# Scores of two wide cross attentions from rounded parts and rests instead of float32

### What is the reference?

```python
def xattn(x, context, w_q, w_kv, w_out, b_out):        # 16 heads of 64; B=4, S=512, SK=64, D=256
    xn = layernorm(x)                                   # layer 0: a second layernorm, gamma, beta
    q = (xn @ w_q).reshape(B, S, 16, 64)
    k, v = split(context @ w_kv)
    scores = einsum('bqhd,bkhd->bhqk', q * 64 ** -0.5, k)   # layer 2: masked
    out = einsum('bhqk,bkhd->bqhd', softmax(scores), v)
    return out.reshape(B, S, 1024) @ w_out + b_out      # layer 0: times tanh(gate)
```

### Which lines change?

A is kept as a rounded part (type fp32r, in st.A) and a rest (st.AL), and x as xh and xl, as other stages already do. The scores are three matmuls of rounded operands, xh A + xh AL + xl A, in place of one of float32. ScalarE reads each fold twice, into st.A and into a float32 buffer st.raw of two places; GpSimd subtracts the one from the other into st.AL. For x ScalarE writes a float32 copy and a rounded one, two places for four batches, and GpSimd subtracts them into xl. GpSimd's order is, in layer 0, four folded keys, all 1/std, the rests of x; in layer 2 all 1/std, four folded keys, the rests of x; the folded keys of later batches come after these.

```diff
@@ -251,7 +251,7 @@
                         dve.tensor_scalar(n.own.X2[:, BT * b + i, :], n.src[:, BT * b + i, :], mv[:, bass.ds(b * BT + i, 1), 0], rstd[:, 1, bass.ds(b * BT + i, 1)],
                                           ALU.subtract, ALU.mult).then_inc(sg("x2_kept"), 1)
 
-        def norm_pool(pool, n):
+        def norm_rstd(pool, n):
             sg = n.sig
             steps = NORM_STEPS[n.kind]
             go = InOrder(pool, *sg.at("rstd_steps", 0))
@@ -274,9 +274,14 @@
                 else:
                     pool.tensor_tensor(rstd[:, 0, k], var[:, 2, k], mhalf[:, k], ALU.pow).then_inc(sg("rstd_ready"), 1)
                 assert go.n == steps * (b + 1), go.n
-            if not n.split:
-                return
-
+
+        def norm_pool(pool, n):
+            norm_rstd(pool, n)
+            if n.split:
+                norm_low(pool, n)
+
+        def norm_low(pool, n):
+            sg = n.sig
             with pool.Fori(0, B // 2) as bo:
                 for v in range(2):
                     b = 2 * bo + v
@@ -1157,7 +1162,11 @@
             st.vT = ar(f"{name}_vT", [P, st.nc, B, SK], F32)
             st.kbd = ar(f"{name}_kbd", [P, st.nc, st.G, SK], F32)
             st.vbd = ar(f"{name}_vbd", [P, st.nc, st.G, SK], F32)
-            st.A = [ar(f"{name}_A{v}", [P, DC, 2, HALF], F32) for v in range(2)]
+            st.A = [ar(f"{name}_A{v}", [P, DC, 2, HALF], F32R) for v in range(2)]
+            low = Arena(nc, WRAW_AT + DC * F * 4)
+            st.AL = [low(f"{name}_AL{v}", [P, DC, 2, HALF], F32R) for v in range(2)]
+            assert low.at <= WRAW_AT + DC * 3 * F * 4
+            st.raw = ar(f"{name}_raw", [P, 2, HALF], F32)
             st.VW = ar(f"{name}_VW", [P, 2, CHUNKS, D], F32)
             at_pt = ar.at - CHUNKS * D * 4
             st.PT = ar(f"{name}_PT", [P, 2, CHUNKS, P], F32)
@@ -1167,13 +1176,13 @@
             xf = [before(f"{name}_xf{v}", [P, DC, S], F32) for v in range(2)]
             st.end = max(ar.at, before.at)
             st.mx, st.sm, st.rc = (small[:, 2 * j:2 * j + 2, :] for j in range(3))
-            st.norm = Norm(kind, x_from, X, xn, xf, gamma=gamma, beta=beta, plain=True)
+            st.norm = Norm(kind, x_from, X, xn, xf, gamma=gamma, beta=beta)
             st.uses, st.plan = cross_uses(st)
             kinds = [k for k, _ in st.uses]
             st.act_reads = sum(k in ("kv", "v", "a") for k in kinds)
             st.sig = cross_signals.stage(dict(
                 wkv_loaded=16, wq_loaded=16, wo_loaded=16, bo_loaded=16, kbd_done=B, vbd_ready=B, mm_full0=len(kinds),
-                mm_read0=st.act_reads, sc_full0=T, sc_read0=T, tp_full=T, tp_read=T,
+                mm_read0=st.act_reads, a_low=4 * B, sc_full0=T, sc_read0=T, tp_full=T, tp_read=T,
                 p_ready=T, exp_done=T, soft_steps=3 * T, x_done=T, bias_added=B, bias_ready=1,
                 gate_ready=int(gated), mask_loaded=16 * bool(mask), mask_ready=int(bool(mask))), st.norm.sig, credited=True)
             st.x_to = st.sig.at("x_done", 0)
@@ -1263,16 +1272,17 @@
                 b, i = divmod(n, BT)
                 s = n % 2
                 if i == 0:
-                    u = st.uses.index(("a", 4 * b + 3))
-                    pe.wait_ge(*sg.at("mm_read0", sum(k in ("kv", "v", "a") for k, _ in st.uses[:u + 1])))
+                    pe.wait_ge(*sg.at("a_low", 4 * b + 4))
+                    pe.wait_ge(*sg.at("xl_ready", b + 3))
                 if n >= 2:
                     pe.wait_ge(*sg.at("sc_read0", n - 1))
                 q = slice(n * P, (n + 1) * P)
                 for h in range(2):
                     out = SC[:, s, h * HALF:(h + 1) * HALF]
                     for c in range(DC):
-                        mm = pe.matmul(out, xF[:, c, q], st.A[b % 2][:, c, h, :], start=(c == 0),
-                                       stop=(c == DC - 1 and not st.mask), skip_group_check=True)
+                        for k, (x, a) in enumerate(((xh, st.A), (xh, st.AL), (xl, st.A))):
+                            mm = pe.matmul(out, x[:, c, q], a[b % 2][:, c, h, :], start=(c == 0 and k == 0),
+                                           stop=(c == DC - 1 and k == 2 and not st.mask), skip_group_check=True)
                     if st.mask:
                         mm = pe.matmul(out.rearrange("p (h k) -> p h k", k=SK), identB[:, :], maskB[:, n:n + 1, :].to_broadcast([P, 8, SK]),
                                        start=False, stop=True, skip_group_check=True)
@@ -1334,7 +1344,10 @@
                     b, (c, h) = n // 4, divmod(n % 4, 2)
                     if b >= 2 and n % 4 == 0:
                         act.wait_ge(*sg.at("sc_full0", BT * (b - 1)))
-                    ins = act.activation(st.A[b % 2][:, c, h, :], bank, ACT.Copy)
+                    act.activation(st.A[b % 2][:, c, h, :], bank, ACT.Copy)
+                    if n >= 2:
+                        act.wait_ge(*sg.at("a_low", n - 1))
+                    ins = act.activation(st.raw[:, n % 2, :], bank, ACT.Copy)
                 else:
                     b = n // 4
                     if b >= 2 and n % 4 == 0:
@@ -1372,6 +1385,7 @@
             act.wait_ge(*sg.at("mm_full0", last["a", 0] + 1))
             spread(st.kbd, st.kT, 1, "kbd_done")
             soft(0)
+            act.wait_ge(*sg.at("xl_ready", B + 2))
             for n in range(T):
                 b, i = divmod(n, BT)
                 for kind, k in st.plan[n]:
@@ -1455,7 +1469,27 @@
             assert steps[0] == 3 * T
 
         def cross_pool(pool, st):
-            norm_pool(pool, st.norm)
+            sg = st.sig
+
+            def fold_low(n):
+                b, (c, h) = n // 4, divmod(n % 4, 2)
+                u = st.uses.index(("a", n))
+                pool.wait_ge(*sg.at("mm_read0", sum(k in ("kv", "v", "a") for k, _ in st.uses[:u + 1])))
+                if b >= 2:
+                    pool.wait_ge(*sg.at("sc_full0", BT * (b - 1)))
+                pool.tensor_tensor(st.AL[b % 2][:, c, h, :], st.raw[:, n % 2, :], st.A[b % 2][:, c, h, :].bitcast(F32), ALU.subtract)\
+                    .then_inc(sg("a_low"), 1)
+
+            if st.x_from is x0:
+                for n in range(4):
+                    fold_low(n)
+            norm_rstd(pool, st.norm)
+            if st.x_from is not x0:
+                for n in range(4):
+                    fold_low(n)
+            norm_low(pool, st.norm)
+            for n in range(4, 4 * B):
+                fold_low(n)
 
 
         HN, OW = 16, 17
```

### What did one profiled run look like?

How to read it: one execution, slowest core, us unless ns; L and a number is a source line. 1 busy time by engine, 2 the same in 40 slices (tenths; PEclk the granted TensorE clock), 3 DMA queues, 4 the chain that set the end, 5 groups by cost and what they waited for, 6 DMA issues and landing times.

```text
span 2604.1 us, 34993 instructions
## 1 busy us (share of the span) xinstructions
PE 2296.8 (88%) x13924; PEld 1861.6 (71%) x13930; DVE 1386.6 (53%) x2213; ACT 1232.8 (47%) x1847; POOL 495.4 (19%) x416
## 2 busy tenths in 40 slices
PE   6995999969755799899999999999898899958995
PEld 4774999946434567789999999999675444348895
DVE  2665666666686266533333333333465555356664
ACT  3432777734355343344444454444433355526663
POOL 2001788710000000000000000000002100027882
PEclk9996999979877799899999999999999699869997
DMA  3003566620200000000000100100000000036564
GB/s 115 1 1 112 206 209 226 202 97 1 102 1 1 1 1 1 33 17 17 33 17 17 33 17 33 43 1 1 1 1 11 2 2 2 4 97 209 196 209 136
DMA packets 52077, 156.65 MB, mean 60 GB/s; under 512 B 13506, under 2 KB 30671, under 8 KB 40016
## 3 DMA queue, kind: packets, MB, share of 16 engines
q0 software_dynamic: 22080, 104.98, 12.0%
q1 hardware_dynamic: 29840, 49.48, 5.7%
HBM read 139.45 MB, written 18.38 MB: 61 GB/s over the span
## 4 chain that ended last, share of the span: by engine, by line
PE 82%; DVE 9%; issue 3%; ACT 2%; DMA 2%; SPq 1%; DVEq 0%; POOL 0%; ACTq 0%; POOLq 0%
PE PS L464 14%; PE PS L442 14%; PE PS L811 11%; PE PS L828 7%; PE PS L1299 4%; PE PS L1274 4%; PE PS L2279 2%; PE PS L1593 2%; PE PS L1613 2%; PE PS L2292 1%; PE PS L1248 1%; PE PS L2258 1%; PE PS L1286 1%; PE PS L1231 1%; PE PS L1581 1%
## 5 line engine op out<-in xcount | busy, mean ns | idle before, releaser
L582 DVE TENSOR_TENSOR L2f_hl<-L2f_h,L2f_hh 128x512 fp32r<-128x512 f32 x256 | 177.3, 693 | 453.6 <-ACT L2f_hh L516 453.6
L513 ACT ACTIVATE L2f_h<-PS,cols 128x512 f32<-128x512 f32 x256 | 176.0, 688 | 370.1 <-PE PS L442 370.1
L464 PE MATMUL PS<-L2f_w2h,L2f_hh 128*128 128x256 f32 x1024 | 290.4, 284 | 0.0
L464 PE MATMUL PS<-L2f_w2h,L2f_hl 128*128 128x256 f32 x1024 | 290.3, 283 | 0.0
L464 PE MATMUL PS<-L2f_w2l,L2f_hh 128*128 128x256 f32 x1024 | 290.3, 283 | 0.0
L266 POOL TENSOR_SCALAR var<-mv 128x4 f32<-128x4 f32 x20 | 5.6, 282 | 1102.4 <-DVE mv L220 1102.4
L442 PE MATMUL PS<-xh,L2f_w1h 128*128 128x512 f32 x512 | 203.4, 397 | 2.1 <-DVE xl L564 2.1
L464 PEld LDWEIGHTS PS<-L2f_w2l,L2f_hh 128*128 128x128 f32 x1024 | 196.3, 192 | 12.3
L442 PE MATMUL PS<-xh,L2f_w1l 128*128 128x512 f32 x512 | 203.7, 398 | 0.0
L464 PEld LDWEIGHTS PS<-L2f_w2h,L2f_hh 128*128 128x128 f32 x1024 | 195.2, 191 | 11.6
L442 PE MATMUL PS<-xl,L2f_w1h 128*128 128x512 f32 x512 | 203.2, 397 | 0.0
(11 more groups left out here) (493 smaller groups left out, 5923.5 us busy)
## 6 DMA issues: line engine op xcount, KB each, us to landing
Wff<-in_L_w SPq DMA_DIRECT2D x18, 1024.0 KB, 4.9
Wraw<-in_L_wkv SPq DMA_DIRECT2D x2, 2048.0 KB, 7.7
L0f_z<-L0f_back SPq DMA_DIRECT2D x8, 512.0 KB, 7.4
L3f_z<-L3f_back SPq DMA_DIRECT2D x8, 512.0 KB, 8.2
X<-in_x SPq DMA_DIRECT2D x1, 2048.0 KB, 9.1
Wraw<-in_L_wq SPq DMA_DIRECT2D x2, 1024.0 KB, 9.8
Wraw<-in_L_wo SPq DMA_DIRECT2D x2, 1024.0 KB, 12.4
L0f_rows<-L0f_XN SPq DMA_DIRECT2D x4, 512.0 KB, 4.8
```

The lines of the kernel that those rows point to most:

```text
L464: mm = pe.matmul(out, st.hT[hi][:, n % 4, i * P:(i + 1) * P], st.w2[e % 2][wi][:, fc, :], start=(fc == 0 and i % 2 == 0 and k == 0), stop= ...
L513: act.activation(st.h32[:, n % 4, :], PS[:, n % 4, :], ACT.Gelu, bias=bias)
L582: dve.tensor_tensor(st.hT[1][:, n % 4, :], st.h32[:, n % 4, :], st.hT[0][:, n % 4, :].bitcast(F32), ALU.subtract)\
```

### How long did it take before?

| | |
|---|---|
| median of three runs | 2610.52 us |
| profiled execution, its own time | 2605.94 us |
| its span | 2604.1 us |
| TensorE busy over the span | 2296.8 us (88%) |
| VectorE, ScalarE, GpSimd busy | 1386.6, 1232.8, 495.4 us |
| chain that ended last | TensorE 82%, VectorE 9% |
| share of that chain on the score matmuls (line 1274) | 4% |
| first score of layer 0, of layer 2 | 56.3 us, 912.3 us after the span's start |
| last score of layer 0, of layer 2 | 194.8 us, 1054.6 us |
| TensorE busy between 126 and 197 us (layer 0) | 69.99 of 71.00 us |
| last two copies into xF in layer 0 (line 320) | 1.45 us, from 54.80 us |
| the read of the fourth folded key of layer 0 (line 1337) | 0.60 us, from 43.24 us |

### What happened to the run time?

Slower: a run takes 0.56% more time than it did.

The changed kernel takes 2621.27 us (median of 16 runs, 2613.25 to 2632.83); the kernel before, on the same chips, 2608.44 us (16 runs). The ratio is 1.0056, 95% interval 1.0038 to 1.0074: slower by 10 to 19 us. In a later comparison on another chip it was 2627.86 against 2609.01 us, a ratio of 1.0079 (1.0055 to 1.0102).

What follows compares the result with a forecast made beforehand. TensorE was taken to bound the wide attentions' loops. Savings of 10.7 us a stage, less 13 us in layer 0's head and 3 in layer 2's, gave about 5 us together: 2605 us, 2592 to 2620 in 8 of 10 cases.

Steps and rivals of the forecast that it cites:

- TensorE sets the loop's pace and three rounded matmuls save 0.17 us: Loops of the wide attentions: TensorE always busy; three rounded matmuls take 0.69 us against 0.86 for one float32.
- 10.7 us saved a stage: Loops of layers 0 and 2: 0.17 us on each of 64 score matmuls, 10.7 us a stage, 21.4 in both.
- The head of layer 0 costs 13 us, that of layer 2 costs 3: Before the first score: layer 0 starts at about 69 us instead of 56; layer 2's longer reads 1.7, doubled copies 1.5.
- All other stages stay as they are: Outside the two wide attentions: tacitly no change; the prediction gave no term or size for these stages.
- The way to a slower kernel: GpSimd twice the estimate (7 us layer 0, 4 layer 2), TensorE's lower clock some 7 us: 2624 us; slower by over 0.5%: 0.13.

### Why was the prediction wrong?

The prediction was 2605 us, no change within 0.5%, with the two wide attentions 5 us shorter in all. The kernel became slower by 0.56% (0.38 to 0.74%), 2621 us, 1 us outside the range.

**Main cause: layer 0's first score waits some 15 us longer, and its loop gives back only 7.** From ScalarE's first copy into kbd to the first score (the head), layer 0 takes 34.3 us after the change and 18.9 before (means of three traces each); the loop over the 16 tiles takes 150.5 instead of 157.5. Layer 0's attention is 8.4 us longer; layer 2's is 2.3 us shorter (head 24.5 instead of 18.8, loop 153.3 instead of 161.3). Together the attentions lose 6 us, where 5 were to be gained. More than half of layer 0's delay is the place of the 1/std behind the folded keys: with all 1/std computed ahead of the folded keys the head was 25.6 us, and in the kernel before, with its 1/std made to wait for the read of the fourth folded key and nothing else changed, the kernel took 2615.86 us against 2609.01. Another 2.3 us are GpSimd's rests of x: with these also given to VectorE the head was 23.3 us. The 4.4 us that stay were not tested apart.

**Second cause: the stages that nobody edited run at a lower granted TensorE clock.** The kernel lost 13 us in the first comparison and 19 in the second. By the traces the attentions hold 6 of them, and 11 of the 18 and 24 us by which the forecast was missed; what is left lies outside them. What lowers the clock there is open; the step on the other stages below has the numbers.

Step by step:

- *TensorE sets the loop's pace and three rounded matmuls save 0.17 us.* Right: a tile takes 8.90 instead of 9.55 us, so 0.16 on each of its four score matmuls. By the Trainium skill (FP8 and Floating Point Precision, TensorE Precision Notes) a true float32 matmul makes four passes through the array; the trace comes near that, with 0.86 us for one against 2.79 us for twelve rounded ones, 0.23 each: a factor of 3.7.
- *10.7 us saved a stage.* Oversized: the loops gave 7.0 and 8.0, together 6 us less than the sum has. It counts all 16 tiles, but of the 15 steps from one tile's exponential to the next only ten got shorter in layer 0 (about 8.9 instead of 9.5 us) and eleven in layer 2. Layer 0's first three and last two take what they took before, 6.3 to 8.3 us, but for one that grew by 0.8. At the start VectorE sets the pace: in layer 0 the first scores end at 77.8 us, and the chain that ended last (start, us, what) then runs on VectorE, but for one exponential, until tile 1's transposes at 91.45, 13.6 us later; before, TensorE took the chain over at tile 0's transposes, 6.5 us after the scores:

```profile
77.93 1.24 DVE small L1423
...
80.45 1.07 ACT L0x_Pr L1374
...
83.08 2.03 DVE L0x_Pr L1442
85.11 1.15 DVE small L1423
...
91.45 1.09 PE PS L1296 x8
```

At the end of layer 0's loop no folds are left, and the chain goes from TensorE's transposes and outputs to VectorE and back. The scores are not on it, before or after, so cheaper ones save nothing there. The changed kernel:

```profile
188.54 1.09 PE PS L1296 x8
189.63 3.47 PE PS L1309 x16
...
193.13 0.49 DVE X L1451
...
194.15 1.11 DVE small L1436
...
195.58 1.24 DVE L0x_Pr L1442
...
196.86 1.09 PE PS L1296 x8
```

- *The head of layer 0 costs 13 us, that of layer 2 costs 3.* The mechanism was right, the sizes too small: 15.4 and 5.7. The sum took GpSimd's rests at 1.1 and 2.1 us; they took 1.28 at the median, up to 2.26 in the loop, and 2.36. And it left out what they do to VectorE: two tiles of normalised x in each layer, 0.41 us alone, took 2.1 to 2.6 us beside a rest of x. With the rests of x made by VectorE itself no tile took over 0.42 us, and each head was 2.3 us shorter than with GpSimd making them. The Trainium skill (GPSIMD Engine Reference, Key points) says that GpSimd shares its SBUF interfaces with VectorE and contends with VectorE instructions in a 2-port mode or with two SBUF inputs; the held tiles agree with contention, and no run here shows the mode.
- *All other stages stay as they are.* This was tacit, and it failed. In both whole traces of the change the stages behind layer 2's attention take 1543.1 and 1540.5 us, before 1529.9 and 1529.1. From the first trace of each, before and then after (length; busy time of TensorE, its weight loads, VectorE, ScalarE and GpSimd, each with its instructions; granted clock; DMA):

```profile
1074.20:2604.10 1529.90, 1407.11 (x8740) 1141.68 (x8740) 722.64 (x1145) 722.01 (x1134) 235.48 (x204) 0.94 0.15 48
```

```profile
1082.10:2625.20 1543.10, 1420.92 (x8740) 1148.17 (x8740) 722.61 (x1145) 723.33 (x1134) 235.44 (x204) 0.93 0.14 48
```

TensorE is busy 13.8 us longer with the same 8740 matmuls, and idle for 122.8 and 122.2 us: no wait was added. What differs is the granted clock. Of its two levels, 2.4 and 1.2 GHz, the clock records of the two traces have the lower one for 173 us before and for 203 us after; 30 us at half the clock put off 15 us of work at full clock, by estimate, near the 13.8. The size is less sure than the direction: the traced executions of the kernel before were faster than its median and those of the change slower in one comparison of two, so the traces overstate the difference, and their sums do not add up to the measured one. But it is not the traces' chance alone: on the chip of the second comparison the granted clock of the whole kernel was 0.926 in the mean of 22 executions before and 0.917 in nine after, by estimate 49 us more at the lower level. The traces put some 25 of these into the two heads, where TensorE waits; the others would put off about 12 us of work, near the 13 that the attentions leave of the 19.

- *The way to a slower kernel* was GpSimd at twice its estimates, with TensorE at its lower clock for two more tiles of scores: 2624 us. The measured 2621 us is near it by luck. GpSimd's subtractions took 1.28 and 2.36 us against estimates of 1.1 and 2.1, and in both kernels and both layers TensorE left the lower clock during the first tile's scores (in layer 0 a granted clock of 0.56 over that tile before, 0.57 after).

**What stays open.** Why the clock is lower in stages that the change does not touch. It is not a later start by itself: with the 1/std moved and nothing else, these stages grew by 3 to 5 us in all. It comes with layer 2's scores alone too: changed only there, the kernel took 1541.0 us behind them, and the same 679.1 as before between; its time was then level with the kernel before (ratio 1.0001). With 1/std first, and with the rests of x on VectorE besides, the part behind took 1534 and 1535 us. Moving TensorE's later instructions, with a start 34 us later, gave 684.7 us between the attentions and left the part behind alone; that does not settle it. The kernel with the rests of x on VectorE beat the one with 1/std first alone by 12 us, only 2.7 of them in its attentions; its executions ran at a higher granted clock, 0.923 against 0.919 in the mean, and why is open as well.

### What carries over to other kernels?

Work that is cheap in total can be dear by its place: sum what stands between the last input and the first use, engine by engine and in program order, before the saving in the loop is counted, and put statistics that are ready early ahead of work that becomes ready late. Where GpSimd takes over a pass to spare VectorE, look in the trace for VectorE instructions several times their usual length beside it. And measure untouched stages too: a difference of half a per cent can lie in the granted clock of stages that nobody edited.

### What was not expected of the hardware?

- A VectorE instruction of 0.41 us took up to 2.43 us in layer 0 and 2.56 in layer 2 beside a GpSimd subtraction of 2.36 us: the spared engine was held by the one that spared it. The subtraction itself takes VectorE 1.22 us. The Trainium skill (GPSIMD Engine Reference, Key points) calls VectorE about twice as fast at elementwise work; these two numbers agree.
- Stages with the same instructions took 11 to 14 us longer of some 1530 in the changed kernel, at a lower granted clock, with the same matmuls and the same idle time of TensorE, 122 us. In two traces of the kernel before they repeated within 1 us.
- 337 semaphore increments ahead of TensorE's program put off its first work from 18.6 to 53.0 us after the span's start.
